# FFN with routed experts: the gather of routed rows accumulates into the residual

**Trace summary.** How to read it: one execution, slowest core, us unless ns; L and a number is a source line. 1 busy time by engine, 2 the same in 40 slices (tenths; PEclk the granted TensorE clock), 3 DMA queues, 4 the chain that set the end, 5 groups by cost and what they waited for, 6 DMA issues and landing times. The chain is left out here.

```text
span 2708.9 us, 48245 instructions
## 1 busy us (share of the span) xinstructions
PE 2113.3 (78%) x15592; PEld 1461.7 (54%) x15592; DVE 1514.0 (56%) x4196; ACT 1394.5 (51%) x2765; POOL 1134.5 (42%) x1600
## 2 busy tenths in 40 slices
PE   5555797631699999999989999999999665699760
PEld 4444675520356666666656666666665544577540
DVE  7554563542356676666756666666664555455441
ACT  3443564420356666666655666656664443566440
POOL 1655003466344444444444443444441265400556
PEclk9777998865689999999999999999999777899885
DMA  5244786631778888878888787877783113488762
GB/s 140 91 134 157 225 235 193 189 101 38 189 217 232 221 232 235 223 225 221 229 216 215 224 227 219 230 220 228 218 239 85 33 43 131 120 244 236 209 194 76
DMA packets 382766, 496.50 MB, mean 183 GB/s; under 512 B 43956, under 2 KB 316212, under 8 KB 382516
## 3 DMA queue, kind: packets, MB, share of 16 engines
q1 hardware_dynamic: 326964, 308.74, 43.5%
q0 software_dynamic: 53248, 184.07, 20.8%
q10 hardware_dynamic: 2304, 0.61, 0.1%
HBM read 252.56 MB, written 214.95 MB: 173 GB/s over the span
## 5 line engine op out<-in xcount | busy, mean ns | idle before, releaser
L1315 DVE CUSTOM_DVE_ANT_0 at_junk<-at_ps_s,at_rel 128x512 bf16<-128x512 f32 x1024 | 666.1, 688 | 405.6 <-PE at_ps_s L984 389.6
L1121 ACT ACTIVATE at_probs<-at_ps_t 128x512 f32<-128x512 f32 x1024 | 560.1, 596 | 502.4 <-PE at_ps_t L969 501.9
L969 PE MATMUL at_ps_t<-tab_ident,at_rel 128*128 128x128 f32 x3328 | 499.3, 291 | 0.0
L517 POOL DMA_INDIRECT ffn_zg<-rows_z,rows_home x256 | 249.5, 975 | 479.3 <-issue 408.2
L969 PEld LDWEIGHTS at_ps_t<-tab_ident,at_rel 128*128 128x128 f32 x3328 | 374.0, 146 | 82.5 <-issue 23.8
L507 POOL DMA_INDIRECT rows_x<-ffn_xe,rows_index x256 | 254.5, 994 | 265.7 <-ACT ffn_xe L459 184.2
L718 DVE TENSOR_TENSOR ffn_h<-ffn_silu,ffn_ps_gate 128x512 f32<-128x512 f32 x248 | 170.4, 687 | 349.2 <-ACT ffn_silu L480 252.6
L956 PE MATMUL at_ps_t<-at_qs,at_ks 25*128 25x256 f32 x2048 | 301.7, 337 | 59.8 <-DMA at_qs<-at_mrow 59.5
L480 ACT ACTIVATE ffn_silu<-ffn_ps_mid 128x512 f32<-128x512 f32 x248 | 149.3, 602 | 380.0 <-PE ffn_ps_gate L319 225.7
L956 PEld LDWEIGHTS at_ps_t<-at_qs,at_ks 25*128 25x128 f32 x2048 | 190.3, 189 | 285.0 <-ACT at_probs L1121 134.6
L1009 PE MATMUL at_ps_v<-at_probs,at_v 128*32 128x256 f32 x4096 | 337.2, 402 | 0.0
(11 more groups left out here) (196 smaller groups left out, 3363.4 us busy)
## 6 DMA issues: line engine op xcount, KB each, us to landing
at_band<-at_src POOLq DMA_DIRECT2D x256, 574.0 KB, 4.9
at_rel<-at_band SPq DMA_DIRECT2D x512, 143.5 KB, 3.8
ffn_w_expert<-rows_w SPq DMA_DIRECT2D x92, 768.0 KB
ffn_xg<-rows_x SPq DMA_DIRECT2D x92, 256.0 KB
rows_z<-ffn_y SPq DMA_DIRECT2D x92, 256.0 KB
rows_x<-ffn_zero SPq DMA_DIRECT2D x46, 256.0 KB
at_qs<-at_q_hi SPq DMA_DIRECT2D x128, 64.0 KB
at_ks<-at_k_hi SPq DMA_DIRECT2D x128, 64.0 KB
```

Source lines behind the costliest of these rows:

```text
L517: pool.indirect_dma_start(zg[:, t % RZ, k, s, :], None, rows.z[g], bass.IndirectOffsetOnAxis(home[:, q, k, t % PAIR * T + s, :], 0)).then_ ...
L969: ins = pe.matmul(ps_t[:, i, HALF * n + P * l:HALF * n + P * (l + 1)], rel[:, c % RREL, l, 2 * hp + i, kb * P:(kb + 1) * P], ident[:], sta ...
L1121: act.activation(probs[:, kp, 2 * hp + i].rearrange("p n q -> p (n q)"), ps_t[:, i, :], ACT.Exp).then_inc(exp_done.sem, 1)
L1315: dve.tensor_tensor_reduce(out=junk[:, i, :], in0=ps_s[:, i, :], in1=rel[:, c % RREL, l, h, :], scale=1.0, scalar=-3e38, op0=ALU.add, op1= ...
```

**Starting point.**

| | before |
|---|---|
| time, median of 3 runs | 2716.89 us (2708.53 to 2722.66) |
| profiled execution: its own time | 2712.26 us |
| profiled execution: its span | 2708.9 us |
| TensorE busy | 2113.3 us (78%) |
| VectorE busy | 1514.0 us (56%) |
| ScalarE busy | 1394.5 us (51%) |
| GpSimd busy | 1134.5 us (42%) |
| gathers on GpSimd, 256 | 249.5 us |
| waits of VectorE for a gather, 16 | 124.1 us |
| waits of GpSimd for VectorE's additions ahead of a gather, 10 | 71.1 us |
| the two additions of a tile, VectorE, each | 679 to 743 ns |

**Computes.**

```python
scores_aE = x_aD @ router_DE
topv_aK, topi_aK = jax.lax.top_k(scores_aE, 2)
...
h_EaF = jax.nn.silu(mid_EaF) * sw_EaF
out_EaD = jnp.einsum('eaf,efd->ead', h_EaF, w_out_eFD)
...
out_aD = shared_out_aD + jnp.sum(out_EaD, axis=0)
...
x = x + 0.5 * ffn(layernorm(x))
x = x + attention(layernorm(x))
x = x + 0.5 * ffn(layernorm(x))
```

**Change tried.** An indirect gather now adds the fetched rows to X in SBUF itself (`compute_op=ALU.add`), so the buffer `zg` and VectorE's two additions per tile go. The two gathers of a tile write the same place, so the second half waits until the first has landed; two tiles are gathered together, first halves of both, then second halves of both. A group's gathers wait until the shared expert's output is in X for all its tiles. The store, or the statistics, of a tile waits for the gather's own semaphore; the six places between the jobs lie one job later.

```diff
-        zg = sb("zg", [P, RZ, 2, T, D])
...
-            t = (n - FIRST_B[1] - 7) // 2
+            t = (n - FIRST_B[1] - 8) // 2
...
-        def got_by(t):
+        def got_by(t, half):
 
             earlier = 0 if first else len(range(t % RZ, NA, RZ))
-            return 16 * 2 * T * (earlier + t // RZ + 1)
+            return 16 * T * (2 * (earlier + t // RZ) + half)
...
             def store_result(t):
 
-                sp.wait_ge(z_added, t + 1)
+                sp.wait_ge(z_in[t % RZ], got_by(t, 2))
...
-            def gather(t):
+            def gather(t, k):
                 q, g = t // PAIR, 0 if t < CUT else 1
-                pool.wait_ge(home_done, g + 1)
-                if t >= RZ:
-                    pool.wait_ge(z_added, t - RZ + 1)
-                for k in range(2):
-                    for s in range(T):
-                        pool.indirect_dma_start(zg[:, t % RZ, k, s, :], None, rows.z[g],
-                                                bass.IndirectOffsetOnAxis(home[:, q, k, t % PAIR * T + s, :], 0)).then_inc(z_in[t % RZ], 16)
+                if k == 1:
+                    pool.wait_ge(z_in[t % RZ], got_by(t, 1))
+                elif t >= RZ:
+                    pool.wait_ge(z_in[t % RZ], got_by(t - RZ, 2))
+                for s in range(T):
+                    pool.indirect_dma_start(X[:, t * T + s, :], None, rows.z[g],
+                                            bass.IndirectOffsetOnAxis(home[:, q, k, t % PAIR * T + s, :], 0),
+                                            compute_op=ALU.add).then_inc(z_in[t % RZ], 16)
...
-                for t in range(lo, hi):
-                    gather(t)
+                pool.wait_ge(home_done, g + 1)
+                pool.wait_ge(added, hi)
+                for t in range(lo, hi, PAIR):
+                    for k in range(2):
+                        gather(t, k)
+                        gather(t + 1, k)
...
-            def add_routed(t):
-                tile = X[:, t * T:(t + 1) * T, :]
-                dve.wait_ge(z_in[t % RZ], got_by(t))
-                dve.wait_ge(added, t + 1)
-                dve.tensor_tensor(tile, tile, zg[:, t % RZ, 0], ALU.add).then_inc(z_step, 1)
-                dve.wait_ge(z_step, t + 1)
-                dve.tensor_tensor(tile, tile, zg[:, t % RZ, 1], ALU.add).then_inc(z_added, 1)
-                if store is None:
-                    dve.wait_ge(z_added, t + 1)
-                    for s in range(T):
-                        dve.bn_stats(STATS[:, t * T + s, :], X[:, t * T + s, :])
+            def take_stats(t):
+                dve.wait_ge(z_in[t % RZ], got_by(t, 2))
+                for s in range(T):
+                    dve.bn_stats(STATS[:, t * T + s, :], X[:, t * T + s, :])
...
-                        if gathered_at(n) is not None:
-                            add_routed(gathered_at(n))
-            for t in LATE:
-                add_routed(t)
+                        if store is None and gathered_at(n) is not None:
+                            take_stats(gathered_at(n))
+            if store is None:
+                for t in LATE:
+                    take_stats(t)
```

More of the change, by code:

```diff
@@ L177, in ffn_phase @@
         z_in = rows.z_in
-        z_step, z_added, stored = signal("z_step"), signal("z_added"), rows.stored
+        stored = rows.stored
         block = phase.enter_context(nc.Block())
@@ L191, in gathered_at @@
         def gathered_at(n):
-            t = (n - FIRST_B[1] - 7) // 2
-            return t if n < JOBS and (n - FIRST_B[1] - 7) % 2 == 0 and GROUPS[0][0] <= t < GROUPS[0][1] else None
+            t = (n - FIRST_B[1] - 8) // 2
+            return t if n < JOBS and (n - FIRST_B[1] - 8) % 2 == 0 and GROUPS[0][0] <= t < GROUPS[0][1] else None
         LATE = [t for t in range(NA) if t not in [gathered_at(n) for n in range(JOBS)]]
```

**Effect.** Change in run time: +2.5%.

| | before | after |
|---|---|---|
| time, median of 10 runs each | 2716.97 us | 2780.77 us (2774.52 to 2797.81) |
| ratio | | 1.0247 (1.0219 to 1.0275) |
| profiled execution: its own time, its span | 2712.26, 2708.9 us | 2775.63, 2773.8 us |
| VectorE busy | 1514.0 us | 1470.8 us |
| GpSimd busy | 1134.5 us | 1286.1 us |

The change made the kernel 2.5% slower. The last line of this block is from the page of before.

What follows compares the result with a forecast made beforehand. The prediction took GpSimd's gathers to set the time where the change acts. Earlier gather ends, 3 and 10 us, plus 1.4 us per tail, sum to about 15 us saved: 2702 us, range 2688 to 2740.

Steps and rivals of the forecast that it cites:

- The step that failed: Gathers on GpSimd in both FFNs: an accumulating gather's issue time was taken as unchanged, 0.947 us each.
- room for a second read: Gathers after 575 us in the first FFN: DMA is 0.32 busy, so the accumulation's second read fits.
- The strongest way to a slower kernel: Behind both gates: 0.5 us more for each of 96 gathers, 48 us, about 2750 us; slower by over 0.5%: chance 0.25.
- The gain of 15 us: Ends of both FFNs: 3 and 10 us from gathers ending earlier, plus 1.4 us from each tail.
- gathers without waits for VectorE's additions: Both FFNs: gathers end near 642 instead of 644.9 us and near 2693.3 instead of 2703.1 us.
- a store 4 us to land: Before the last 48 gathers of each FFN: an estimated 4 us for the last expert-row store to land.
- GpSimd sets the end of both FFNs: Where the change acts, GpSimd sets the time: 0.947 us per gather, 10.1 us per tile of eight.
- The pairs hide the landing: Between a tile's halves: four other gathers, 5 us, cover the 1.6 us landing of a gather's data.
- The last tile's additions left the tail: End of each FFN: the tail loses its last tile's two additions, 1.4 us.

**Why the prediction was wrong.**

**The main cause.** An indirect gather that adds to its destination takes GpSimd 1.55 us, a plain one 0.947 us. With the 0.30 us between two, each of an FFN's 128 gathers now takes 1.85 us, one after the other. GpSimd then has no time left over: from the first gather's start to the last one's went 238.1 and 236.2 us in the two FFNs, against 204.7 and 190.3 us before with all waits included. These 79.3 us, less 14.4 us in the rest of the span, are the loss of 64.9 us between the profiled spans. With this operation alone put into the kernel before, its buffers (zeroed at the start of each FFN) and VectorE's additions kept, the kernel took 2793.20 us, 1.0275 times the kernel before (1.0239 to 1.0311); the whole change has 1.0247 (1.0219 to 1.0275).

**The step that failed** is the one the prediction called its weakest: "I take the issue time as unchanged". From a DMA share of 0.32 it argued that there was room for a second read. The room was there, but the gather's time on GpSimd rose by 0.6 us all the same, and the load of the DMA engines does not set it. The gathers kept nearly the same pace at a DMA share of 0.99 beside the expert jobs (39 gathers in 73 us) and of 0.29 after them (39 in 70 us), and in a run that gathered only 64 of the 128 columns GpSimd's time stayed at 1.55 us. The price falls on GpSimd, for the most part per instruction: with 64 rows in place of 128 a gather took 1.41 us instead of 1.54 us. What GpSimd does in the added 0.6 us, whether it works or waits, is not in the trace. The Trainium skill, "DMA: Bandwidth & Descriptors", section "SWDGE vs HWDGE vs iDMA", says that adding during a DMA is tied to GpSimd, where software computes the descriptors. No run here issued it from another engine; the trace fits in so far as the 0.6 us appear on GpSimd and not in the landing (1.6 us before, 1.7 us after).

**The strongest way to a slower kernel** that the prediction named came close to the mechanism, with too small a size. It took 0.5 us more for each of 96 gathers, those that wait in the two FFNs for the last store of expert rows (the gates), and came to 2750 us. Measured were 0.6 us, and they count for all 256 gathers: at 1.85 us per gather the first group is not yet done when the last expert rows are stored (526.7 us in the first FFN, while its 80 gathers last from 427.4 us to 578.1 us), so GpSimd no longer waits for that store ahead of the second group.

**The gain of 15 us.** The prediction expected that gathers without waits for VectorE's additions end earlier: the first group's 80 early, and the other 48 right behind the last store of expert rows, at 577.5 us in the first FFN. Even at the old issue time this would not have come, as it took the time of that store to be unchanged. With the accumulation taken out of the changed kernel (X is then overwritten), GpSimd's time was 0.944 us again and the kernel took 2785.69 us, 1.0307 times the kernel before (1.0245 to 1.0369). The 80 gathers ended early, at 535.2 us, as forecast (near 540 us). But in a row, with a start every 1.25 us, they held up the expert jobs: TensorE waited 51.73 us at one place and did 26 products in 50 us, the last store came at 607.0 us, and the last 48 gathers followed after a pause of 74.84 us. (The prediction gave a store 4 us to land, which no run shows; here the first gather behind it started 3.0 us after its issue.) The waits for VectorE that the prediction read as a cost had also been pauses in which the jobs got on. The kernel before shows a like hold, shorter, in its first tiles of gathers (timeline; ScalarE and TensorE):

```profile
456.40 0.60 ACT L480 ACTIVATE ffn_silu<-ffn_ps_mid 128x512 f32<-128x512 f32 x1 [9.84 <-remote]
...
466.29 0.59 ACT L435 COPY ffn_oT<-ffn_ps_out 128x512 f32<-128x512 f32 x1 [4.51 <-remote]
...
467.02 0.76 PE L319 MATMUL ffn_ps_out<-ffn_h_hi,ffn_w_expert 128*128 128x512 f32 x1 [16.02 <-issue]
```

This also explains why the expert jobs end earlier after the change (in the first FFN 99.3 us from the first gather to the last store of expert rows, against 139.2 us before): at 1.85 us per gather they are no longer held up. The kernel before with the operation alone exchanged bears this out, with 104.9 us for the same stretch. This earlier end could not show, as GpSimd ends the FFN at 667 us. With plain gathers spaced by a fill on GpSimd to one every 1.50 us the new structure took 2694.69 us, 0.9897 times the kernel before (0.985 to 0.9944), though its output lacks the additions. So the loss of the change is the pace of the accumulating gather. A gain from the structure showed only at 1.50 us per gather; at 1.33 us (2782.74 us) and at 1.71 us (2735.86 us) there was none.

**What held.** GpSimd sets the end of both FFNs. Its waits for VectorE, 71.1 us at 10 places, are gone. The pairs hide the landing: no gather of after waits for an earlier one. The last tile's additions left the tail: from the end of the last gather to the next phase, or to the end, it took 4.9 and 5.8 us before and 3.6 and 4.4 us after, 1.3 and 1.4 us less; 1.4 us were predicted.

**What to carry to other kernels.**

Adding in the DMA takes work from VectorE, which had slack, and gives it to the engine that issues the gathers; before such a swap, multiply the number of gathers in the stage by the time of one on GpSimd, and see whether that run is the longest. A price that no row shows is best taken from one small run of that operation, since a free DMA share tells nothing about the issuing engine. A wait that a change removes may have been a pause for others: look at what the other engines do in the stretches with and without it.

**What the runs showed of the hardware.**

- An accumulating indirect gather of 128 rows of 128 float32 costs GpSimd 1.55 us (1.54 us in the second FFN), with 64 columns of each row the same 1.55 us, with 64 rows 1.41 us; a plain one 0.944 to 0.953 us. The bytes on GpSimd's DMA queue stay at 184.07 MB, and its packets rise from 53248 to 81920.
- Plain indirect gathers of 128 rows that start every 1.25 or 1.33 us hold up TensorE and ScalarE, which read none of their data, for tens of us (51.73 us at the longest place shown above), at a DMA share of 0.28 and 0.32. At 1.50 and 1.71 us, and at 1.85 us with accumulation, they run on. What stands between TensorE's last product and ScalarE's start in these stretches is not in the trace, and no run took it apart: this stays open.
